# Two transformer layers on one core: the stages behind the attention as one static, interleaved program

**Profile.** The page is one execution under the profiler, slowest core; times in us unless marked ns, Lnnn a source line. Parts: engine busy times, 40 slices in busy tenths (PEclk is TensorE's granted clock), DMA queues, the critical chain, the costliest instruction groups (busy, mean ns, idle before and its releaser), DMA issues.

```text
span 644.9 us, 10634 instructions
## 1 busy us (share of the span) xinstructions
PE 587.1 (91%) x3612; PEld 388.8 (60%) x3612; DVE 363.0 (56%) x1003; ACT 329.4 (51%) x843; POOL 290.1 (45%) x416
## 2 busy tenths in 40 slices
PE   2857999999999999999999989999998679999985
PEld 1534565666666665656666654866865346867854
DVE  4536756668676777666766623123131655667665
ACT  2505676676766676666757655245244335133140
POOL 2225666657987578966598625122121320101001
PEclk9998999999999999999999998999999778999998
DMA  8311233221111111011111000000000000000011
GB/s 203 70 50 49 100 120 100 82 91 43 56 50 50 50 50 66 35 67 42 58 42 58 33 1 18 1 17 16 0 16 33 17 33 0 2 16 16 4 30 33
DMA packets 20917, 29.31 MB, mean 45 GB/s; under 512 B 3396, under 2 KB 10180, under 8 KB 20616
## 3 DMA queue, kind: packets, MB, share of 16 engines
q1 hardware_dynamic: 20872, 28.75, 13.6%
HBM read 8.03 MB, written 1.05 MB: 14 GB/s over the span
## 4 chain that ended last, share of the span: by engine, by line
PE 61%; POOL 13%; DVE 9%; issue 7%; DMA 5%; ACT 2%; DVEq 1%; SPq 1%; POOLq 0%; ACTq 0%
PE banks L1084 10%; PE banks L937 10%; PE banks L944 9%; PE banks L983 8%; PE banks L1107 7%; POOL probs L415 4%; DMA rope_s<-rope_b 4%; PE banks L994 3%; POOL k_rot L407 2%; PE banks L1165 2%; POOL rstd L388 2%; PE banks L926 2%; PE banks L1147 1%; POOL xm L426 1%; DVE rope_b L561 1%
## 5 line engine op out<-in xcount | busy, mean ns | idle before, releaser
L775 ACT ACTIVATE probs<-banks,negmax 128x512 f32<-128x512 f32 (+3 forms) x256 | 132.0, 524 | 66.2 <-DVE negmax L567 63.6
L415 POOL TENSOR_SCALAR probs<-probs,recip 128x512 f32<-128x512 f32 (+3 forms) x256 | 132.7, 533 | 54.5 <-DVE recip L573 54.3
L567 DVE TENSOR_REDUCE negmax<-banks 128x2 f32<-128x1024 f32 (+3 forms) x128 | 102.2, 819 | 61.1 <-PE banks L937 60.9
L944 PEld LDWEIGHTS banks<-ident,probs 128*128 128x128 f32 x640 | 69.2, 141 | 66.9 <-issue 40.9
L944 PE MATMUL banks<-ident,probs 128*128 128x128 f32 x640 | 97.6, 283 | 4.6 <-POOL probs L415 3.2
L937 PE MATMUL banks<-k_rot,q_rot 64*128 64x256 f32 (+3 forms) x512 | 96.9, 476 | 3.3 <-POOL k_rot L407 3.3
L388 POOL TENSOR_TENSOR rstd<-vareps,minus_half 128x4 f32<-128x4 f32 x28 | 28.4, 1014 | 143.5 <-DVE vareps L515 143.5
L983 PE MATMUL banks<-pt,lat_tok 128*64 128x256 f32 (+3 forms) x512 | 76.0, 439 | 0.0
L407 POOL TENSOR_TENSOR q_rot<-rope_a,rope_s 128x512 f32<-128x512 f32 x32 | 40.8, 1276 | 49.0 <-DMA rope_s<-rope_b 49.0
L786 ACT COPY pt<-banks 128x512 f32<-128x512 f32 x64 | 37.9, 592 | 38.7 <-PE banks L944 38.7
L561 DVE TENSOR_TENSOR rope_b<-banks,rope 128x512 f32<-128x512 f32 x64 | 43.9, 686 | 17.2 <-PE banks L915 14.2
(11 more groups left out here) (147 smaller groups left out, 915.0 us busy)
## 6 DMA issues: line engine op xcount, KB each, us to landing
rope_s<-rope_b SPq DMA_DIRECT2D x128, 128.0 KB, 2.0
xn<-xns SPq DMA_DIRECT2D x11, 256.0 KB, 2.3
w<-in_w SPq DMA_DIRECT2D x2, 768.0 KB
rope<-in_rope SPq DMA_DIRECT2D x4, 256.0 KB, 10.5
we<-in_we SPq DMA_DIRECT2D x2, 512.0 KB
out_x<-x_sb SPq DMA_DIRECT2D x4, 256.0 KB, 2.3
x_sb<-in_x SPq DMA_DIRECT2D x1, 768.0 KB, 7.3
wqk_raw<-in_wqk SPq DMA_DIRECT2D x2, 384.0 KB, 12.9
```

What stands on the lines that cost most here:

```text
L415: last = nc.gpsimd.tensor_scalar(cols, cols, recip[:, par, k, u:u + 1], 1.0, ALU.mult, ALU.mult)
L567: V.tensor_reduce(negmax[:, par, k], score_ps[k % 2][:, :, 0:n], AX.X, ALU.max, negate=True).then_inc(max_done, 1)
L775: last = A.activation(probs[par][:, u, query_tile_at(j):query_tile_at(j + 1)], score_ps[k % 2][:, u, 0:P * (j + 1)], ACT.Exp, bias=negmax[ ...
L944: last = tr(ps[:, at + (j - kt) * P:at + (j - kt + 1) * P], probs[m.parity(ahead)][:, u, query_tile_at(j) + kt * P:query_tile_at(j) + (kt ...
```

**Starting point.**

- time, median of 3 runs: 645.31 us (642.45 to 648.64)
- the profiled execution: 646.72 us, span 644.9 us
- PE busy: 587.1 us (91%), 3612 matmuls
- DVE busy: 363.0 us (56%)
- ACT busy: 329.4 us (51%)
- POOL busy: 290.1 us (45%)
- mean granted TensorE clock: 0.976

**Reference program.**

```python
x = x + layernorm(latent_attention(layernorm(x)))   # 16 heads of 64, latent 64, RoPE, causal softmax
x = x + layernorm(mlps(layernorm(x)))               # shared MLP + top-1 of 2 routed MLPs, hidden 512
x = x + layernorm(feature_attention(layernorm(x)))
x = x + layernorm(experts(layernorm(x)))            # shared gated MLP (256) + top-2 of 16 experts of 64

def mlps(x):
    one_hot = one_hot_of(argmax(x @ gate_w.T))      # masked rows: an unchosen MLP sees zeros
    h = relu(einsum("end,edh->enh", x[None] * one_hot.T[:, :, None], w1) + b1)
    return (h @ w2 + b2).sum(0) + relu(x @ sw1 + sb1) @ sw2 + sb2

def feature_attention(x):                           # per token and head of 8; no sum over tokens
    q, k = (exp(-square(x @ W + b) * 0.5) for W, b in ((Wq, bq), (Wk, bk)))
    coeff = sum(q * k, axis=head_channels)
    return (coeff * (x @ Wv + bv)) @ Wo + bo

def experts(x):
    w, idx = top_k(x @ gate_w.T, 2); dispatch = scatter(softmax(w), idx)
    moe = einsum("teh,te,edh->td", silu(einsum("td,ehd->teh", x, w1)), dispatch, w2)
    return moe + (silu(x @ sfc1.T) * (x @ sfc2.T)) @ sfc3.T
```

**Change tried.** The three loops over stages become one static program. The feature attention of batch c-1 is cut into pieces that stand between the down products of the MLP of batch c; that of batch 2 stands in MLP 3, and that of batch 3 in the experts of batches 0 and 1. GpSimd does the centring, the residual add and the norm of all rows (VectorE those of the last batch at the end), with two sets of statistics buffers. The DMA from `xns` to `xn` goes; TensorE transposes from `xns`. The feature attention uses bank 6 for its projections, coefficients and output one after the other. Operands of 1, 3 and 48 rows are padded with zeros to 128 rows, and five memsets stand at the start on GpSimd. ScalarE's copies of expert weights stand behind the first MLP's activations and no longer in front of them.

```diff
...
+        b2 = sb("b2", [P, NT * D])
+        bo = sb("bo", [P, NT * D])
+        spread = sb("spread", [P, EC, P], F32R)
+        disp_t = sb("disp_t", [P, S], F32R)
...
-            with sp.Fori(1, B) as c:
-                to_transpose(in_a, c, c, NT * c)
-            with sp.Fori(0, B) as c:
-                to_transpose(in_b, c, B + c, NT * B)
-            for c in range(B):
-                to_transpose(in_c, c, 2 * B + c, NT * B)
...
+            def power(n):
+                inv_std(LN1 + n, vareps[n % 2][:], rstd[n % 2][:])
+
+            def centre(n, dst, src):
+                pool.wait_ge(rstd_done, LN1 + n)
+                for i in range(NT):
+                    last = nc.gpsimd.tensor_scalar(dst(i), src(i), meanvar[n % 2][:, i, 0:1], rstd[n % 2][:, i:i + 1],
                                                    ALU.subtract, ALU.mult)
-                last.then_inc(in_a if of_x else y_centred, 1)
-
-            def add_rows(b):
-                pool.wait_ge(y_centred, b + 1)
+                last.then_inc(centred, 1)
+
...
+            def residual(n, c, done):
+                power(n)
+                centre_y(n, c)
+                add_rows(n, c, done)
+
+            def normed(n, c):
+                power(n)
+                centre_x(n, c)
 
...
+            for c in range(1, B):
+                by_expert(c)
+                residual(ROWS_B[c - 1], c - 1, x_added)
+                normed(ROWS_B[c - 1] + 1, c - 1)
+                if c > 1:
+                    residual(ROWS_C[c - 2], c - 2, x_added)
+                feature_product(c - 1)
+                if c > 1:
+                    normed(ROWS_C[c - 2] + 1, c - 2)
+
...
-            def front(c, n, ybase, ready, to=None):
-
-                dve.wait_ge(y_out, ybase + c + 1)
-                residual(c, n + 1)
-                dve.drain()
-                src = lambda i: x_sb[:, chunk_tile(c, i)].rearrange("p a d -> p (a d)")
-                mean_rstd(src, n + 2)
-                dst = lambda i: xns[:, chunk_tile(c, i)].rearrange("p a d -> p (a d)")
-                centred(dst if to is None else to, src).then_inc(ready, 1)
-
...
+            choose(2)
+            dve.wait_ge(mlp_out, 2)
+            y_stats(ROWS_B[1], 1)
+            x_stats(ROWS_B[1] + 1, 1, 6)
+            dve.wait_ge(feat_out, 1)
+            y_stats(ROWS_C[0], 0)
+            x_stats(ROWS_C[0] + 1, 0, 7)
+            weigh_values(1)
...
+            for c in (1, 2):
+                mlp_hidden(c)
+                mlp_input(c + 1)
+                feature_input(c - 1)
+                feature_maps(c - 1)
+                feature_output(c - 1)
+                mlp_output(c)
...
+            def feature_projection(c, i):
+                if i == 0:
+                    pe.wait_ge(xb_done, c + 1)
+                    if c:
+                        pe.wait_ge(feat_out, c)
+                else:
+                    pe.wait_ge(sq_done, 2 * c + i)
+                mm(bank[6][:], wqkvo[:, i], xT_b[:], start=True, stop=True).then_inc(qkv_ps, 1)
+
+            def feature_coeff(c):
                 pe.wait_ge(prod_done, c + 1)
-                mm(bank[4][:], headsum[:], qkprod[:], start=True, stop=True).then_inc(coeff_ps, 1)
+                pe.wait_ge(v_done, c + 1)
+                mm(bank[6][:], headsum[:], qkprod[:], start=True, stop=True).then_inc(coeff_ps, 1)
+
+            def feature_down(c):
                 pe.wait_ge(oT_done, c + 1)
-                token_product(oT, wqkvo[:, 3], 0, False, True).then_inc(sub_ps, 1)
-
-            with pe.Fori(0, B) as c:
-                feature_attention(c)
-
-            def experts(c, ahead):
-
-                pe.wait_ge(xT_done, 2 * B + c + 1)
-                for i in range(NT):
-                    last = mm(bank[1][:, i * E:(i + 1) * E], xT[:, i * P:(i + 1) * P], gate1[:], start=True, stop=True)
+                mm(bank[6][:], ones[:], bo[:], start=True, stop=False, skip_group_check=True)
+                token_product(bank[6], oT, wqkvo[:, 3], False, True).then_inc(feat_ps, 1)
+
...
+            for c in (1, 2):
+                mlp_up(c)
+                mlp_bias(c)
+                mlp_down(c, 0, 2)
+                mlp_input(c + 1)
+                mlp_down(c, 2, 4)
+                feature_input(c - 1)
+                mlp_down(c, 4, 5)
+                feature_projection(c - 1, 0)
+                mlp_down(c, 5, 6)
+                feature_projection(c - 1, 1)
+                mlp_down(c, 6, 7)
+                feature_projection(c - 1, 2)
+                mlp_down(c, 7, 10)
+                feature_coeff(c - 1)
+                mlp_down(c, 10, 11)
+                feature_down(c - 1)
+                mlp_down(c, 11, 12)
+            mlp_up(3)
...
+            for c in range(B):
+                up(c, 0)
+                up(c, 1)
+                if c == 1:
+                    feature_coeff(3)
+                up(c, 2)
+                up(c, 3)
+                dispatch_transposed(c)
+                if c == 1:
+                    feature_down(3)
+                up(c, 4)
+                up(c, 5)
+                for i in range(6, K):
+                    shares(c, i - 4)
+                    up(c, i)
+                shares(c, 6)
+                if c + 1 < B:
+                    expert_input(c + 1)
+                for i in range(7, K):
+                    down(c, i - 7, i - 6)
+                    shares(c, i)
+                if c + 1 < B:
+                    logits_of(c + 1)
+                if c == 0:
+                    down(c, 3, 5)
+                    feature_input(3)
+                    down(c, 5, 6)
+                    feature_projection(3, 0)
+                    down(c, 6, 7)
+                    feature_projection(3, 1)
+                    down(c, 7, 8)
+                    feature_projection(3, 2)
+                    down(c, 8, K)
+                else:
+                    down(c, 3, K)
```

More of the change, by code:

```diff
@@ L492, in feature_product @@
                 nc.gpsimd.tensor_tensor(qkprod[:], qk[:, 0], qk[:, 1], ALU.mult).then_inc(prod_done, 1)
[L494 to L500, removed]
+            by_expert(0)
+            residual(ROWS_A[3], 3, x_added)
+            normed(ROWS_A[3] + 1, 3)
+            weights_split()
+            for c in range(1, B):
[7 more added lines that the diff above has]
+                    normed(ROWS_C[c - 2] + 1, c - 2)
+            residual(ROWS_B[3], 3, x_added)
+            normed(ROWS_B[3] + 1, 3)
+            residual(ROWS_C[2], 2, x_added)
+            feature_product(3)
+            normed(ROWS_C[2] + 1, 2)
+            residual(ROWS_O[0], 0, out_ready)
+            residual(ROWS_C[3], 3, x_added)
+            normed(ROWS_C[3] + 1, 3)
+            residual(ROWS_O[1], 1, out_ready)
+            residual(ROWS_O[2], 2, out_ready)
+            power(ROWS_O[3])
         @block.vector
@@ L725, in x_low, with expert_hidden @@
                 V.tensor_tensor(xT_lo[:], bank[0][:], xT_hi[:].bitcast(F32), ALU.subtract).then_inc(x_lo_done, 1)
-            def expert_hidden(c):
-                for i in range(SC):
-                    k = (EC + SC) * c + i
-                    dve.wait_ge(silu_done, k + 1)
-                    dve.wait_ge(side_ps, k + 1)
+            def expert_hidden(c, first, last):
+                for i in range(first, last):
+                    dve.wait_ge(silu_done, K * c + i + 1)
+                    dve.wait_ge(side_ps, K * c + i + 1)
@@ L742, in output @@
-            def output(c, n):
-                dve.wait_ge(y_out, YC + c + 1)
-                residual(c, n + 1).then_inc(out_ready, 1)
-            dve.wait_ge(late_set, 2)
-            x_low(0)
-            for c in range(2):
-                dispatch(c)
-                expert_hidden(c)
-                x_low(c + 1)
-                front(B - 2 + c, LN_C + 2 * c, YB, in_c)
-            dispatch(2)
-            expert_hidden(2)
+            choose(0)
+            dve.drain()
+            y_stats(ROWS_A[3], 3)
@@ new lines, in _ @@
+            x_stats(ROWS_C[0] + 1, 0, 7)
+            weigh_values(1)
+            choose(3)
+            dve.wait_ge(mlp_out, 3)
+            y_stats(ROWS_B[2], 2)
+            x_stats(ROWS_B[2] + 1, 2, 8)
+            dve.wait_ge(feat_out, 2)
+            y_stats(ROWS_C[1], 1)
+            x_stats(ROWS_C[1] + 1, 1, 9)
+            x_low(0)
+            weigh_values(2)
+            dispatch(0)
+            dve.wait_ge(mlp_out, 4)
+            y_stats(ROWS_B[3], 3)
+            expert_hidden(0, 0, 2)
@@ new lines, in _ @@
+            dispatch_low(0)
+            expert_hidden(0, 2, 7)
+            x_stats(ROWS_B[3] + 1, 3, 10)
+            x_low(1)
+            expert_hidden(0, 7, K)
+            dve.wait_ge(feat_out, 3)
+            y_stats(ROWS_C[2], 2)
+            dispatch(1)
+            expert_hidden(1, 0, 2)
+            x_stats(ROWS_C[2] + 1, 2, 11)
+            weigh_values(3)
+            dispatch_low(1)
+            expert_hidden(1, 2, 4)
+            dve.wait_ge(exp_out, 1)
```

(212 more changed lines are left out.)

342 lines of the change are left out of this document (132 added, 210 removed).

**After the run.** Faster: a run takes 5.2% less time than it did.

The new kernel takes 611.66 us in the median (610.25 to 615.61) against 646.42 us for the kernel before on the same chip. The ratio is 0.948, 95% interval 0.941 to 0.954. The time is inside the predicted range, 8 us under the predicted 620 us. Ratios are taken over the executions in the faster of the chip's two states; of all kernels here only the one with all three parts undone had slower ones, two of ten, and its median includes them.

The account below looks back on a forecast made before the run. The prediction took TensorE to bound the kernel behind the attention except in the feature attention. From 645.3 us it subtracted 22.4 (interleaving) and 4 (clock) and added 1 (new waits), giving 620 us, range 610 to 632.

Parts of the forecast that it names:

- TensorE is the bound, except in the feature attention: Behind the attention: TensorE busy 39.93 of 40 us in the MLP stage; the four feature batches, 43.9 us, wait on small engines.
- TensorE's own work is 5.4 us a batch, so 22.4 us are gained: Feature attention: interleaved with MLP or expert products, its four batches cost TensorE 21.5 us instead of 43.9, saving 22.4 us.
- 4 us of clock: Start of the experts: the first 5 us at clock 0.50 cost 2.2 us, the recovery about as much; 4 us regained.
- 1 us of new waits, net: Normed rows and bank 6: centring on GpSimd, fixed engine order and a bank used in turn add 1 us net.
- The way to a slower kernel: GpSimd's fixed order: 3 us TensorE waits at some nine hand-overs, clock falls, 652 us; chance of slower by over 1%: 0.02.

**Why the prediction held, and which of its steps did not.**

**The outcome and its cause.** The kernel went from 646.4 to 611.7 us (ratio 0.948). Three parts of the change carry all of it: with all three taken out of the new kernel it took 649.4 us, 1.002 of the time before. Taken out singly, counted from the first MLP product to the end in one profile each, they cost 16.9 us (feature attention no longer between other products), 12.6 us (expert logits and tanh back in their own batch) and 9.4 us (no zero padding of the 48-row spread products to 128 rows). Their sum is 38.9 us, and all three together cost 39.1 us. The agreement to 0.2 us is closer than such profiles allow, since executions of one kernel differ by some 5 us.

**"TensorE is the bound, except in the feature attention": right for the feature attention and the MLPs.** (In the experts TensorE waited 5.4 us as well, see below.) The 44.0 us of four feature batches held waits of 11.2 us on GpSimd's and VectorE's products, and a mean granted clock of 0.83. In the new kernel 0.6 us of those waits are left and the clock is 1.00. With the pieces put back one after the other, up to five waits of 0.7 to 1.3 us for a batch returned and the kernel took 626.8 us.

**"TensorE's own work is 5.4 us a batch, so 22.4 us are gained": the size was wrong.** An MLP batch with a feature batch inside takes 31.2 us, without it 24.3 us: 6.9 us, of which 1.0 us is a wait on normed rows and some 6.0 us are work. A float32 product of 512 columns is two records, and the sum counted one, so a projection was priced at 0.6 us and takes 0.9:

```profile
432.12 1.07 PE L1238 MATMUL banks<-xT_b,wqkvo 128*128 128x512 f32 x2
433.03 1.05 PE L1192 MATMUL banks<-w,hid 128*128 128x128 f32 x8
```

The four output products (0.9 us for 1.2) and the transposes (0.4 us for 1.2) were priced too high, which hid most of that. In all, the three feature batches in the MLPs cost 119.6 - 24.0 - 3 x 24.3 = 22.7 us, and the fourth 25.5 + 25.0 - 2 x 21.8 = 6.9 us. So the gain of this term is 44.0 - 29.6 = 14.4 us, not 22.4. Of the missing 8 us, 4.2 us are waits on normed rows, 2.4 us are the work, 0.8 us are the first expert logits, which stood in the stretch of 43.9 us and had to be done all the same, and 0.6 us are a wait on VectorE's product that stayed.

**"4 us of clock": right in size, half of it by luck.** The idle feature attention did cost the first expert products their clock. The twelve shared up products of the first expert batch went from 5.28 us (532.98 to 538.26 us) to 2.94 us (508.53 to 511.47 us), 2.3 us for the 2.2 that were forecast. The recovery, priced at about as much again, was not there: the clock was 0.95 from 538.3 to 540 us and 1.00 behind. Another 2.2 us came from the first MLP batch, 26.14 us before and 23.97 us after, which the prediction did not name. Before, TensorE had a break of 0.82 us in front of the first transposes of the MLPs, and a lower clock soon after. These are the transposes in the timeline, then the windows from 390 to 395 us before and after:

```profile
388.49 0.63 PE L1078 MATMUL banks<-ident,xn 128*128 128x128 f32 x4 [0.82 <-issue]
...
390.00:395.00 5.00, 5.00 (x14) 2.37 (x14) 2.08 (x11) 1.37 (x2) 4.32 (x6) 0.67 0.01 2
...
390.00:395.00 5.00, 5.00 (x15) 2.25 (x16) 2.35 (x12) 3.23 (x5) 2.45 (x5) 1.00 0.00 2
```

The new kernel has no such break, its first gate product starts 0.9 us earlier, and it kept the 24.0 us with the three parts taken out. That the break lowered the clock is likely but was not tested apart, and which of the remaining edits removed it is not shown.

**The missing step: the experts.** The prediction left the expert stage as it was but for its clock and a net 1 us of waits. The stretch from the first expert product to the end went from 111.9 to 101.0 us with a feature batch of 6.9 us added to it: 17.8 us less. The padding was in the diff and was given no term. But behind a 128-row spread product the next weights were loaded 0.24 us ahead of their product, behind a 48-row one they were not, and a pair of spread product and output product recurs after 1.13 us for 1.52. Padding alone, in the kernel before, took it to 638.2 us (ratio 0.985). The Trainium skill ("TensorEngine Tiling (Array Packing)", Key Properties) says that a change of tiling mode drains TensorE; the trace is in line with it, though it does not separate a drain from a weight load that may not be pulled ahead. With expert logits and tanh a batch earlier another 5.4 us of waits on silu and the dispatch weights vanished; put back, the two made the kernel take 624.2 us.

**"1 us of new waits, net": about right, by luck.** Centring on GpSimd was priced at 372 ns a block, from the mask, which multiplies by one scalar per row. Centring subtracts one scalar and multiplies by another and takes 797 ns, four blocks 3.1 us and not 1.5. Rows of it stood in the trace of before, inside the attention (792 to 798 ns). TensorE waited 4.2 us for the normed rows, and 1.8 us for VectorE in the experts; 5.4 us of old waits in the experts went, 0.6 us net. With the x rows centred by VectorE the MLP part was 4.0 us shorter and the expert part 8.3 us longer (616.6 us in all), so in the experts, where VectorE stands between ScalarE and TensorE, the slower engine was the better choice.

**The way to a slower kernel** (GpSimd's fixed order stalls some nine hand-overs by 3 us each) did not come: there were three waits on normed rows, the longest 2.3 us.

Together: 14.4 (features, with the waits on normed rows) + 4.5 (clock) + 5.4 (old waits in the experts) - 1.8 (new ones) + 10 (padding) + 0.9 (the first gate product earlier) = 33.4 us, of 35.4 us between the two spans; 2 us are not accounted for. The two large errors, 8 us too much for the features and 10 us missing for the padding, went against each other. That the forecast came within 8 us of the time is owed to this as well.

**What to carry to other kernels.**

When a diff changes the rows of an operand, look in the timeline at whether the weight load starts ahead of its product or with it, in front of and behind that shape; padding with zeros to the shape of its neighbours can pay although the columns stay. Before pricing a stretch of TensorE from a row, divide the count of records by the number of products in the code, and take the start-to-start distance. For an engine that takes over work, use a row with the same operation and the same kinds of operands. Ask, stage by stage, whether the engine that is relieved stands between two others.

**What the runs showed of the hardware.**

- A change between 48-row and 128-row products cost TensorE 0.29 us for each 48-row product on average, 0.39 us in a dense alternation; the 48-row product itself took 0.50 us for 0.48. Whether TensorE drains at the change or only loads the weights late is open.
- GpSimd took 372 ns for a 128x128 block multiplied by one scalar per row, and 797 ns for one with a scalar per row subtracted and another multiplied; VectorE took 343 ns for the latter. Whether the second scalar or the operation makes the difference on GpSimd was not tested.
- With the feature attention bare, TensorE waited 0.68, 0.78, 0.78 and 1.30 us between single products, and the granted clock then fell to 0.50: the head sum took 2.07 us instead of 1.02. The same waits in the batch before left the clock at 1.00, so waits of this size lower it in some places and not in others.
